# Bank table for the first attention, inverse sums on GpSimd, and a value product left out at two steps and made up later

## The edit

The ring of seven banks becomes a table with one row for each of the eight steps of a unit (`PLAIN`, and `TURNED` and `AFTER_TURNED` for units in and behind which the accumulator is turned). In it the two banks of `maxima` always lie side by side in order, so that one reduction reads both. The inverse of the sums for units 5 and 11 is made by GpSimd, as a power of -1 directly ahead of its multiplication, in place of a reciprocal on VectorE. Steps 51 and 100 make no value product; every later one is made one step later (after the second, two steps later), and from step 114 on a list tells which products go in which step: mostly two in one step and none in the next. The third transpose of an accumulator moves from step 117 to 118. The banks of the last steps, of the group norm's halves and of the accumulator of unit 14 are numbered anew.

```diff
@@ -46,47 +46,61 @@
 E_RING = 9
 M_RING = 3
 SLOTS = 3
-RAW_AT, SHIFT_AT, O_TURN_AT, INVERT_AT = 2, 4, 5, 10
+RAW_AT, SHIFT_AT, O_TURN_AT = 2, 4, 5
 
 V_LAG = 3
 LAST_UNIT = STEPS - TILES
 LAST_TURN = LAST_UNIT - TILES + 3
+SKIPPED = (6 * TILES + V_LAG, 12 * TILES + V_LAG + 1)
+VALUES_AT = [[] if i < V_LAG or i in SKIPPED else [i - V_LAG - sum(i > s for s in SKIPPED)] for i in range(TAIL)]
+VALUES_AT += [[109, 110], [], [111, 112], [], [113, 114], [], [115, 116], [117], [118, 119], [], [120, 121], [122], [123, 124], [125]]
 
 V_SLOT = [p % 3 if p < 6 else 0 for p in range(PAIRS)]
 V_ORDER = [p for s in range(3) for p in range(PAIRS) if V_SLOT[p] == s]
 SLOT_PAIRS = [sum(V_SLOT[p] == s for p in range(PAIRS)) for s in range(3)]
 SLOT_FIRST = [sum(SLOT_PAIRS[:s]) for s in range(3)]
 
-OUT_BANK = [7] * 14 + [6, 7]
+OUT_BANK = [7] * 14 + [0, 7]
 OUT_HALF = [u % 2 for u in range(14)] + [0, 0]
 OUT_START = (0, 6, 12, 14, 15)
 SHIFT_COLS = 256
 
 TURNS = (5, 11, 13, 14, 15)
-O_TURN_2_AT, O_TURN_3_AT = STEPS - 11, STEPS - 3
-
-RING_BANKS = (1, 0, 6, 5, 4, 3, 2)
-TAIL_BANK = (2, 0, 4)
-
-RING = []
-for _i in range(TAIL):
-    _u, _kt = divmod(_i, TILES)
-    if _u + 2 < UNITS and _kt == SHIFT_AT:
-        RING.append(("shift", _u + 1, 0))
-    RING += [("max", _i + M_AHEAD, 0), ("max", _i + M_AHEAD, 1)]
-    if _u - 1 in TURNS[0:2] and _kt in (O_TURN_AT, O_TURN_AT + 1):
-        RING.append(("turn", TURNS.index(_u - 1), _kt - O_TURN_AT))
-    RING += [("s", _i, 0), ("s", _i, 1)]
-RING_AT = {x: n for n, x in enumerate(RING)}
-
-
-def ring_bank(kind, n, part=0):
-
-    return RING_BANKS[RING_AT[kind, n, part] % len(RING_BANKS)]
+O_TURN_2_AT, O_TURN_3_AT = STEPS - 10, STEPS - 3
+
+TAIL_BANK = (1, 3, 5)
+
+PLAIN = "01 26, 34 50, 12 34, 56 10, 2 34 56, 12 30, 45 16, 23 45".split(", ")
+TURNED = "01 26, 34 50, 12 34, 56 02, 1 34 56, 01 2 43, 56 0 14, 23 56".split(", ")
+AFTER_TURNED = "01 23, 45 60".split(", ") + PLAIN[2:]
+
+
+def bank_users():
+
+    users = []
+    for i in range(TAIL):
+        u, kt = divmod(i, TILES)
+        turned = u - 1 in TURNS[0:2]
+        row = (TURNED if turned else AFTER_TURNED if u == 0 or u - 2 in TURNS[0:2] else PLAIN)[kt].split()
+        if kt == SHIFT_AT:
+            users.append(("shift", u + 1, 0, int(row.pop(0))))
+        users += [("max", i + M_AHEAD, a, int(bank)) for a, bank in enumerate(row.pop(0))]
+        if turned and kt in (O_TURN_AT, O_TURN_AT + 1):
+            users.append(("turn", TURNS.index(u - 1), kt - O_TURN_AT, int(row.pop(0))))
+        users += [("s", i, a, int(bank)) for a, bank in enumerate(row[0])]
+    return users
+
+
+USERS = bank_users()
+BANK_OF = {user[0:3]: user[3] for user in USERS}
+LAST_USER, BEFORE = {}, {}
+for _user in USERS:
+    BEFORE[_user[0:3]] = LAST_USER.get(_user[3])
+    LAST_USER[_user[3]] = _user[0:3]
 
 
 def shift_bank(u):
-    return 6 if u in (0, UNITS - 1) else ring_bank("shift", u)
+    return 6 if u == 0 else 0 if u == UNITS - 1 else BANK_OF["shift", u, 0]
 
 
 LOAD_FROM, LOADS, PREPARE_FROM, PREPARE = 1, 3, 5, 4
@@ -146,6 +160,7 @@
         o_raw = sb("o_raw", [P, 512])
         o_split = sb("o_split", [P, 16, 32])
         o_inv = sb("o_inv", [P, 16, 3])
+        neg_one = sb("neg_one", [P, 16])
         o_all = sb("o_all", [P, TILES, PAIRS, 2, DH])
         normT = sb("normT", [P, NEAR * P])
 
@@ -168,7 +183,7 @@
 
         ps = ctx.enter_context(nc.psum_tensor("ps", [P, 8, 512], F32))
         SLOT_BANK, O_BANK = (4, 2, 0), 6
-        HALF_BANK, GN_BANK = (3, 4), (5, 4)
+        HALF_BANK, GN_BANK = (5, 6), (3, 4)
 
         names = ("bias_ld bias_split bias_zero bias_in ld_x0 ld_x1 ld_ident ld_w ld_small ld_cols ld_pick ld_vo ld_near ld_mean warm idents lam_ps lam_e lam_v lam_done "
                  "dve_c proj_ps q32 q32_last last_parts part0 rest part1 parts0 parts1 parts2 parts3  parts_out picked_ps picked stacks_ld0 stacks_ld1 stacks_ld2 vps v_sb vst "
@@ -188,47 +203,40 @@
             return 16 * (ones + 4 * ((pair + 2) // 3))
 
         def m_slot(b):
-            if b < HEAD:
-                at = SLOT_BANK[b % SLOTS]
-                return ps[:, at:at + 2, :]
-            return ps[:, ring_bank("max", b, 1):ring_bank("max", b, 0) + 1, :]
-
-        def m_bank(b, a):
-
-            if b < HEAD:
-                return m_slot(b)[:, a, :]
-            one, other = ring_bank("max", b, 0), ring_bank("max", b, 1)
-            return ps[:, max(one, other) if (a == 1) == (one > other) else min(one, other), :]
+            at = SLOT_BANK[b % SLOTS] if b < HEAD else BANK_OF["max", b, 0]
+            return ps[:, at:at + 2, :]
 
         def m_free(pe, b):
 
             if b >= HEAD:
-                ring_free(pe, "max", b, 2)
+                banks_free(pe, ("max", b, 0), ("max", b, 1))
             elif b >= SLOTS and (b - SLOTS) % 2 == 0:
                 pe.wait_ge(z["m_over"], b - SLOTS + 2)
             elif b >= SLOTS:
                 pe.wait_ge(z["m_helped"], b - SLOTS + 1)
 
-        def released(at):
-
-            if at < 0:
-                return {0: ("m_helped", HEAD - 2), 1: ("m_helped", HEAD - 2), 2: ("m_helped", HEAD), 3: ("m_helped", HEAD),
-                        4: ("m_over", HEAD), 5: ("m_over", HEAD), 6: ("shiftT_sb", 1)}[RING_BANKS[at]]
-            kind, n, part = RING[at]
+        def released(user, bank):
+
+            if user is None:
+                return (("m_helped", HEAD - 2), ("m_helped", HEAD), ("m_over", HEAD), ("shiftT_sb", 1))[bank // 2]
+            kind, n, part = user
             return {"max": ("m_read", n - HEAD + 1), "s": ("e_done", 2 * n + part + 1), "shift": ("shiftT_sb", n + 1),
                     "turn": ("o_read", 2 * n + part + 1)}[kind]
 
-        def ring_free(pe, kind, n, parts=1, part=0):
-
-            at = RING_AT[kind, n, part] - len(RING_BANKS)
-            first, last = released(at), released(at + parts - 1)
-            if first[0] != last[0]:
-                pe.wait_ge(z[first[0]], first[1])
-            pe.wait_ge(z[last[0]], last[1])
-
-        def bank_free(pe, bank):
-            name, count = released(max(n for n in range(len(RING)) if RING_BANKS[n % len(RING_BANKS)] == bank))
-            pe.wait_ge(z[name], count)
+        def banks_free(pe, *users):
+
+            needed = {}
+            for user in users:
+                name, count = released(BEFORE[user], BANK_OF[user])
+                needed[name] = max(count, needed.get(name, 0))
+            for name, count in needed.items():
+                pe.wait_ge(z[name], count)
+
+        def last_read(pe, *banks):
+
+            for bank in banks:
+                name, count = released(LAST_USER[bank], bank)
+                pe.wait_ge(z[name], count)
 
         @block.sync
         def _(sp):
@@ -308,6 +316,7 @@
                 one = (DH + 1) * s + DH
                 g.memset(v_stage[:, :, heads, one:one + 1], 1.0).then_inc(z["vst"], 1)
             g.memset(neg_half[:], -0.5).then_inc(z["vst"], 1)
+            g.memset(neg_one[:], -1.0).then_inc(z["vst"], 1)
 
             g.wait_ge(z["k_minus"], 1)
             g.wait_ge(z["q32_last"], 1)
@@ -332,6 +341,9 @@
             def normalise(u):
 
                 n = TURNS.index(u)
+                g.wait_ge(z["vst"], 6)
+                g.wait_ge(z["o_read"], 2 * n + 2)
+                g.tensor_tensor(o_inv[:], o_split[:, :, DH:3 * (DH + 1):DH + 1], neg_one[:].unsqueeze(2).broadcast_to([P, 16, 3]), ALU.pow).then_inc(z["o_inv"], 1)
                 g.wait_ge(z["o_inv"], n + 1)
                 for s in range(3):
                     at = (DH + 1) * s
...
@@ -469,7 +481,7 @@
                     act.wait_ge(z["pv_done"], i - E_RING + 1)
                 if i < TAIL:
                     for a in range(2):
-                        nc.scalar.activation(e_ring[:, i % E_RING, a, :], ps[:, ring_bank("s", i, a), :], ACT.Exp).then_inc(z["e_done"], 1)
+                        nc.scalar.activation(e_ring[:, i % E_RING, a, :], ps[:, BANK_OF["s", i, a], :], ACT.Exp).then_inc(z["e_done"], 1)
                 else:
                     nc.scalar.activation(e_ring[:, i % E_RING], ps[:, TAIL_BANK[(i - TAIL) % 3]:TAIL_BANK[(i - TAIL) % 3] + 2, :], ACT.Exp).then_inc(z["e_done"], 2)
 
@@ -541,20 +553,11 @@
                     v.wait_ge(z["shift16_done"], 2 * (u - 1))
                 v.tensor_tensor(neg_top[:, u % 2], neg_parts[:, u % M_RING, :, 0, :], neg_parts[:, u % M_RING, :, 1, :], ALU.min).then_inc(z["final"], 1)
 
-            def invert(u):
-                n = TURNS.index(u)
-                v.wait_ge(z["o_read"], 2 * n + 2)
-                if n:
-                    v.wait_ge(z["o_all"], 3 * n)
-                v.reciprocal(o_inv[:], o_split[:, :, DH:3 * (DH + 1):DH + 1]).then_inc(z["o_inv"], 1)
-
             extras = {}
             for u in range(UNITS):
                 if 0 < u < UNITS - 1:
 
                     extras.setdefault(TILES * (u + 1), []).append((maximum, u))
-                if u - 1 in TURNS[0:2]:
```

(50 more changed lines are left out.)

## The program it belongs to

```python
b, s, d = x.shape                      # (2, 1024, 128), h = 16, dh = 8
q = (x @ Wq + bq).reshape(b, s, h, dh)
k = (x @ Wk + bk).reshape(b, s, h, dh)
v = (x @ Wv + bv).reshape(b, s, h, dh)
lam = jnp.exp((lq1 * lk1).sum(-1)) - jnp.exp((lq2 * lk2).sum(-1)) + LAMBDA_INIT
scores = jnp.einsum('bihd,bjhd->bhij', q, k) * scale * lam[None, :, None, None]
attn = jax.nn.softmax(scores, axis=-1)
out = jnp.einsum('bhij,bjhd->bihd', attn, v)
mean = out.mean(axis=(1, 3), keepdims=True)
var = out.var(axis=(1, 3), keepdims=True)
normed = (out - mean) * jax.lax.rsqrt(var + EPS)
normed = normed * gn_w[None, None, :, :] + gn_b[None, None, :, :]
y = normed.reshape(b, s, d) @ Wo + bo
```

## Baseline

| | before |
|---|---|
| median of 3 runs | 288.41 us (287.81 to 289.55) |
| the profiled execution: its time | 286.77 us |
| the profiled execution: span of the slowest core | 285.0 us |
| spans of all 8 cores | 282.4 to 285.0 us |
| TensorE busy | 265.1 us (93%) |
| VectorE busy | 228.8 us (80%) |
| ScalarE busy | 210.1 us (74%) |
| GpSimd busy | 76.0 us (27%) |
| chain that ended last | TensorE 37%, VectorE 32%, issue 18%, GpSimd 4% |

### Its profile

One profiled execution on the slowest core, in us unless ns is written; L12 is line 12 of the kernel. 1 busy time (PEld: TensorE's weight loads), 2 busy tenths in 40 slices (PEclk: granted clock), 3 DMA queues, 4 the chain that ended last, 5 costly groups with the idle time before them and its releaser, 6 DMA issues.

```text
span 285.0 us, 6557 instructions; the slowest of 8 cores (282.4 to 285.0 us)
## 1 busy us (share of the span) xinstructions
PE 265.1 (93%) x2318; PEld 122.5 (43%) x2324; DVE 228.8 (80%) x483; ACT 210.1 (74%) x464; POOL 76.0 (27%) x128
## 2 busy tenths in 40 slices
PE   6999899999999999999999999988977999999992
PEld 2433232222222322222223233445454567899991
DVE  0658799999999999999998960358799845988762
ACT  2648599999999999999999999413588934866420
POOL 8140000000031253133312500025377621522100
PEclk9999999999999999999999999999999999999998
DMA  6464214333773000000000000005600000298200
GB/s 160 123 228 140 78 47 132 118 113 98 207 186 97 2 4 2 1 3 4 0 3 1 4 3 1 2 0 106 209 3 2 0 3 0 19 265 273 79 0 18
DMA packets 19947, 19.50 MB, mean 68 GB/s; under 512 B 2936, under 2 KB 16904, under 8 KB 19912
## 3 DMA queue, kind: packets, MB, share of 16 engines
q1 hardware_dynamic: 18796, 18.43, 22.9%
q10 hardware_dynamic: 1120, 0.66, 0.9%
HBM read 15.70 MB, written 3.31 MB: 67 GB/s over the span
## 4 chain that ended last, share of the span: by engine, by line
PE 37%; DVE 32%; issue 18%; POOL 4%; DMA 3%; ACT 3%; SPq 1%; DVEq 0%; POOLq 0%
DVE neg_parts L574 18%; PE ps L776 7%; PE ps L755 4%; PE ps L731 3%; PE ps_w L1341 3%; DVE neg_parts L577 2%; DVE neg_parts L578 2%; PE ps L690 2%; PE ps_w L1325 2%; PE ps L698 2%; DVE probs L1192 2%; DMA w_attn<-in_w_attn 2%; PE ps_e L1759 2%; PE ps_w L1355 1%; DMA q_stack<-qk_rows 1%
## 5 line engine op out<-in xcount | busy, mean ns | idle before, releaser
L472 ACT ACTIVATE e_ring<-ps 128x512 f32<-128x512 f32 x228 | 123.8, 595 | 9.7 <-PE ps L755 7.6
L574 DVE TENSOR_REDUCE neg_parts<-ps 128x2 f32<-128x1024 f32 x99 | 115.5, 1216 | 2.6 <-PE ps L731 2.2
L776 PE MATMUL ps<-e_ring,v_stage 128*32 128x256 f32 x1024 | 81.2, 391 | 0.9 <-ACT o_raw L440 0.8
L755 PE MATMUL ps<-q_stack,k_stack 50*128 50x512 bf16 x256 | 49.7, 386 | 0.2
L731 PE MATMUL ps<-k_stack,q_stack 48*128 48x512 bf16 x256 | 48.5, 379 | 1.4 <-DMA q_stack<-qk_rows 0.9
L776 PEld LDWEIGHTS ps<-e_ring,v_stage 128*32 128x32 f32 x1024 | 20.5, 108 | 43.8 <-ACT e_ring L472 29.8
L755 PEld LDWEIGHTS ps<-q_stack,k_stack 50*128 50x128 bf16 x256 | 12.3, 92 | 50.8 <-ACT e_ring L472 27.0
L328 POOL CAST shift<-neg_top 128x8 bf16<-128x8 f32 x15 | 2.9, 191 | 109.7 <-DVE neg_top L542 96.4
L1593 ACT ACTIVATE silu<-ps_e 128x256 f32<-128x256 f32 x32 | 12.3, 385 | 14.6 <-PE ps_e L1746 14.5
L1124 ACT ACTIVATE probs<-probs,bias 128x256 f32<-128x256 f32 x32 | 15.9, 499 | 3.7 <-DVE bias L1199 3.6
L690 PE MATMUL ps<-warm 128*128 128x512 bf16 x59 | 16.8, 414 | 1.6 <-DVE warm L490 1.2
(11 more groups left out here) (229 smaller groups left out, 401.8 us busy)
## 6 DMA issues: line engine op xcount, KB each, us to landing
w_raw<-in_L_ffn_W_up SPq DMA_DIRECT2D x6, 512.0 KB, 8.4
share_all<-share_rows SPq DMA_DIRECT2D x6, 512.0 KB, 5.4
w_down<-in_L_ffn_W_down SPq DMA_DIRECT2D x4, 512.0 KB, 5.6
qk_rows<-parts SPq DMA_DIRECT2D x4, 384.0 KB, 3.1
k_stack<-qk_rows SPq DMA_DIRECT2D x14, 96.0 KB
q_stack<-qk_rows SPq DMA_DIRECT2D x14, 96.0 KB
qk_rows<-parts SPq DMA_DIRECT2D x4, 256.0 KB, 3.4
parts<-in_L_ffn_W_up SPq DMA_DIRECT2D x4, 256.0 KB, 5.8
```

The lines of the kernel that those rows point to most:

```text
L472: nc.scalar.activation(e_ring[:, i % E_RING, a, :], ps[:, ring_bank("s", i, a), :], ACT.Exp).then_inc(z["e_done"], 1)
L574: v.tensor_reduce(to, m_slot(b), AX.X, ALU.max, negate=True).then_inc(z["m_read"], 1)
L755: m = mm(ps[:, bank, :], k_stack[rows, pair, kt * P:(kt + 1) * P], q_stack[rows, pair, 512 * qc:512 * qc + 512], start=True, stop=True)
L776: m = mm(ps[row:row + 32, bank, at:at + 256].rearrange("p (t q) -> p t q", t=2), v_stage[:, kt, 2 * V_ORDER.index(pair) + a, :], e, start= ...
```

## Expected

The prediction took TensorE and VectorE as both nearly full where the change acts. Its terms, -2.1 - 0.7 + 0.2 = -2.6 us, gave 285.8 us, with a range of 283.8 to 288.3 us.

## Measured

Slower: a run takes 2.0% more time than it did.

The changed kernel takes 294.16 us (median of 6 runs) against 288.17 us (median of 6) before. In some executions of either kernel the cores of one die show a lower granted clock and take longer, and every ratio here is taken from the other executions. For this change it is 1.0205 with a 95% interval of 1.0163 to 1.0247: about 2% slower.

The account below looks back on a forecast made before the run.

Parts of the forecast that it names:

- GpSimd has room for the power: Inverse of the sums made on GpSimd at both accumulator changes: said to fit there, with no time added to the sum.
- The left-out product and the vanished wait: At each accumulator change TensorE saves about 0.6 us and a 0.42 us wait, about 1.0 us; two changes give 2.1 us.
- VectorE's idle 0.86 us: Around an accumulator change VectorE idles 0.86 us and loses its 0.44 us reciprocal, so it can follow TensorE's saving.
- The divided reductions: 15 reductions on VectorE take 1.20 us each against about 1.14 whole: 0.9 us, counted as 0.7 us gained.
- the last steps and the rest of the kernel: Last 14 steps: two more value products, 1.0 us on TensorE, counted as 0.2 us lost; the rest keeps its length.
- The slower end that the forecast feared: Banks come back sooner, TensorE waits some 0.3 us in each of 14 units, made-up products cost 1.0 us: 290.5 us.

## Afterwards

### Why the prediction was wrong

The forecast was 285.8 us, 2.6 us less; the kernel took 294.2 us, 6 us more than before.

**The main cause is a step that was passed over in one sentence: that GpSimd has room for the power.** The power takes 8.07 us each time (the reciprocal that it replaces took 0.44 us on VectorE), and GpSimd runs its instructions in the order in which they were written. Behind the power stood three multiplications (1.2 us) and preparations for the next layer (2.5 us), and only then the shift that TensorE needs once in each unit. TensorE waited 2.9 us, and the unit took 12.2 us in place of 9.3; then its granted clock was 0.50, for some 3 us on four cores and for some 7 us on the others, and the next unit took 10.7 to 12.2 us. That is 4.0 to 5.4 us with what the two units ahead gained taken off. The forecast had no term for a fallen clock. With the power alone put into the kernel before, it became 1.0194 of itself (1.0102 to 1.0286). With the reciprocal alone put back into the changed kernel, 1.0205 became 1.0049 (0.9996 to 1.0101). With the power kept and only the multiplications and preparations moved behind the shift, it became 1.0052 (0.9994 to 1.0111). So the length of the power alone did not do the harm: by itself it ended 0.9 us ahead of the row maxima of which the shift is made; the 3.7 us of work behind it made the shift late. The same power stands at the second change too, behind the last shift that TensorE needs, and there TensorE never waited for GpSimd. GpSimd's busy share of 27% of the span said nothing about that; what counts is the longest run of work ahead of the one result that TensorE waits for.

The price could have been estimated from the kernel before, where GpSimd makes two smaller powers (line, count: shortest, median, longest ns, then the times of the first and last start):

```profile
L356 POOL TENSOR_TENSOR gn_rstd<-gn_var,neg_half x1: 568/568/568, 187.3 to 187.3; 128x1 f32<-128x1 f32 x1
```

```profile
L359 POOL TENSOR_TENSOR factors<-variances,neg_half x3: 692/697/705, 190.8 to 192.1; 128x2 f32<-128x2 f32 x3
```

One element per partition takes 0.57 us and two take 0.70, so 0.13 us for one more; for 48 that is an estimate of 0.57 + 47 x 0.13 = 6.7 us, and 8.07 was measured. Either number, next to 9.33 us from shift to shift, would have asked the question of the order.

The Trainium skill (GPSIMD Engine Reference, 3.1 Elementwise — side-by-side cycle accounting) gives 1.96 as the ratio of GpSimd to VectorE for an addition. For power against reciprocal the trace has 8.07 / 0.44, about 18. The measurement decides: the ratio of the addition doesn't carry over to this operation.

**The left-out product and the vanished wait were to bring 1.0 us at each change; they brought 0.3 at the first and nothing at the second.** The 0.3 us is what the four units around the first change differ by between two kernels with the new table and the reciprocal on VectorE, one with every product in its old step (38.72 us) and one with the product left out (38.41 us). At the second, the same two kernels (with ScalarE's copy moved along in the second) have 28.40 and 28.43 us. The forecast gave VectorE's idle 0.86 us as the proof that it can follow. That time does not lie in the step that was made short but behind it: behind the transpose of the shift and in the two steps that are long because of the accumulator's transposes. In the step without a product TensorE is soon through and then waits for banks that VectorE and ScalarE still hold. The changed kernel's TensorE (timeline), and under it VectorE:

```profile
90.37 0.39 PE L752 MATMUL ps<-q_stack,k_stack 50*128 50x512 bf16 x2 [0.41 <-DVE neg_parts L575]
...
91.29 0.39 PE L729 MATMUL ps<-k_stack,q_stack 48*128 48x512 bf16 x2 [0.18 <-ACT e_ring L484]
```

```profile
91.72 2.35 DVE L575 TENSOR_REDUCE neg_parts<-ps 128x2 f32<-128x1024 f32 x2 [0.28 <-PE ps L729]
94.33 1.22 DVE L575 TENSOR_REDUCE neg_parts<-ps 128x2 f32<-128x1024 f32 x1 [0.26 <-PE ps L729]
95.81 4.62 DVE L575 TENSOR_REDUCE neg_parts<-ps 128x2 f32<-128x1024 f32 x4 [0.25 <-PE ps L729]
```

VectorE still idles 0.79 us, in the same three steps as before (0.81 us there): TensorE's saving ran into banks that were not free yet and could not be carried over to the long steps.

**At the second change the left-out product cost time, which the forecast did not see.** All products are a step later by then, but ScalarE's copy of the accumulator was not moved with them. ScalarE stood 0.83 us at the copy, and TensorE then waited 1.11 and 0.55 us. The unit took 11.2 us on four cores and 12.6 to 14.1 us on the other four, where it took 10.24 before. With the reciprocal back and the copy one step later it was 10.65 us on every core, and the whole kernel 0.9998 of the kernel before (0.9953 to 1.0042). On the slowest core of the changed kernel this second change added as much as the first, 4.0 us each; on the four cores whose clock did not fall there it added 1.0 us.

**The divided reductions were to bring 0.7 us and brought nothing.** The steady unit takes 9.33 us with the ring and with the table. A divided reduction does cost VectorE 0.06 us. (The forecast took it from 4.61 / 4, which is 1.15 and not 1.14; from start to start a whole reduction in a queue takes 1.13 us and a divided one 1.20.) But the time saved came back as a wait for TensorE. VectorE's first three reductions behind the row maxima, before and after:

```profile
63.20 2.49 DVE L574 TENSOR_REDUCE neg_parts<-ps 128x2 f32<-128x1024 f32 x2
65.61 0.68 DVE L577 TENSOR_REDUCE neg_parts<-ps 128x1 f32<-128x512 f32 x1
```

```profile
62.22 2.48 DVE L575 TENSOR_REDUCE neg_parts<-ps 128x2 f32<-128x1024 f32 x2
...
64.68 1.23 DVE L575 TENSOR_REDUCE neg_parts<-ps 128x2 f32<-128x1024 f32 x1
```

The third starts 2.41 us behind the first before and 2.46 us after, as it has to wait for TensorE's maxima, which come later. TensorE around the same shift, before and after:

```profile
63.36 0.39 PE L755 MATMUL ps<-q_stack,k_stack 50*128 50x512 bf16 x2
63.88 0.22 PE L796 MATMUL ps<-ident,shift 128*16 128x128 bf16 x1
...
64.93 0.39 PE L755 MATMUL ps<-q_stack,k_stack 50*128 50x512 bf16 x2
65.15 0.38 PE L731 MATMUL ps<-k_stack,q_stack 48*128 48x512 bf16 x2
```

```profile
62.47 0.39 PE L752 MATMUL ps<-q_stack,k_stack 50*128 50x512 bf16 x2
62.89 0.22 PE L793 MATMUL ps<-ident,shift 128*16 128x128 bf16 x1
...
63.94 0.39 PE L752 MATMUL ps<-q_stack,k_stack 50*128 50x512 bf16 x2
64.25 0.39 PE L729 MATMUL ps<-k_stack,q_stack 48*128 48x512 bf16 x2
```

The transpose follows after 0.42 us in place of 0.52, and the maxima behind it after 0.31 in place of 0.22: 0.1 us is won and 0.09 lost again, and the reduction at 64.68 is the one of the maxima at 64.25. That the 0.09 us is the wait for the shift's own bank, which ScalarE's copy frees at 64.11 us, fits the trace, and at the second change the trace names that wait; in the steady units it is argued, not shown.

**About right were the last steps and the rest of the kernel.** For the last steps 0.2 us was counted as lost. From the last shift but one to the last they take 8.58 us (8.63 on the two slowest cores) where they took 8.19; from there to the first transpose for the group norm (L880 before, L870 after) it is 187.57 - 174.78 = 12.79 us where it was 181.03 - 167.79 = 13.24. Together that is nothing lost. Behind it the rest of the kernel takes 103.9 us on the slowest core where it took 104.0. The slower end that the forecast feared, a wait of 0.3 us in each of 14 units for banks that come back sooner, did not come in the steady units; its terms add up to 290.8 us and not to the 290.5 us that it named. At the second change such a wait did come once, the 0.55 us.

### What to carry to other kernels

Before work is moved to an engine with a low share of busy time, find the one result of that engine that others wait for and add up what will stand ahead of it; price the operation by the nearest row of its own kind and engine. Moving long work behind the awaited result brings as much as making it short. Time that an engine idles pays for a saving only in the step in which it idles, unless there are buffers to save it up, and when a stage is moved by a step, its reader on the other engine has to move too.

### What the runs showed of the hardware

- A power on GpSimd takes 0.57 us for 128x1 elements, 0.70 for 128x2 and 8.07 for 128x48, while a multiplication of 128x128 there takes 0.4 us (three in 1.19 us).
- A wait of 2.9 us on TensorE, in a stretch in which it had been busy without a break, brought a granted clock of half on all eight cores: on three it fell during the wait, on five within 1.2 us behind it. That cost another 1.4 to 2.8 us. At the second change waits of 1.1 and 0.55 us, 0.6 us of work apart, were followed by the fall on four of the eight cores, and by none on the other four, on which the unit was 1.5 to 2.9 us shorter. The Trainium skill (TensorE: Matmul & The Clock Gate, Part 1) has it that throttled is the default state and activity lifts it; the trace of the slowest core agrees, with 1.00 before the wait of 2.9 us, 0.50 behind it, and 1.00 again from 118 us on, after over 4 us of work.
- On the two slowest cores of the changed kernel the first two units took 10.5 to 10.6 and 9.9 us where the others had 9.1 to 9.6 and 9.3. One core of the kernel with the reciprocal back and the later copy had 11.3 us there, without the power. What makes single cores lose time at the start was not looked into and stays open.
